# Quantised feed forward of a perceiver: weights prepared in the attention block before, the bias added ahead of the products, tiles turned one ahead

**Trace summary.** The page is one execution under the profiler, slowest core; times in us unless marked ns, Lnnn a source line. Parts: engine busy times, 40 slices in busy tenths (PEclk is TensorE's granted clock), DMA queues, the critical chain, the costliest instruction groups (busy, mean ns, idle before and its releaser), DMA issues. The chain is left out here.

```text
span 2163.8 us, 28411 instructions
## 1 busy us (share of the span) xinstructions
PE 1889.9 (87%) x11709; PEld 981.3 (45%) x11710; DVE 1119.7 (52%) x1343; ACT 916.8 (42%) x1208; POOL 73.7 (3%) x84
## 2 busy tenths in 40 slices
PE   6999999547999599999999999999999998975734
PEld 3344445334566223444443544444444445642522
DVE  3755572134011266555555655545655548974466
ACT  2144447122221211555553555544555535743434
POOL 5000000000200200000000000000000000000000
PEclk9899999777999799999999999999999999987856
DMA  5402321202343200000000000000000000000010
GB/s 161 101 11 69 105 101 41 85 15 90 140 153 95 78 10 20 10 21 11 20 11 20 11 10 20 11 20 11 10 20 11 20 1 1 1 1 15 1 39 20
DMA packets 41889, 86.04 MB, mean 40 GB/s; under 512 B 7144, under 2 KB 26219, under 8 KB 40348
## 3 DMA queue, kind: packets, MB, share of 16 engines
q1 hardware_dynamic: 38780, 64.26, 9.8%
q0 software_dynamic: 2976, 19.93, 2.6%
HBM read 66.74 MB, written 12.06 MB: 36 GB/s over the span
## 5 line engine op out<-in xcount | busy, mean ns | idle before, releaser
L1985 DVE TENSOR_TENSOR a_acc<-a_acc,a_slot 128x1024 f32<-128x1024 f32 x216 | 261.6, 1222 | 351.4 <-ACT a_slot L1901 351.3
L1924 DVE TENSOR_REDUCE a_best_c<-a_duo 128x2 f32<-128x1024 f32 x256 | 301.0, 1220 | 105.0 <-PE a_duo L1756 104.7
L1910 ACT ACTIVATE a_duo<-a_shift 128x1024 f32<-128x1024 f32 x202 | 207.9, 1029 | 126.2 <-DVE a_best_c L1924 118.2
L1901 ACT ACTIVATE a_slot<-a_duo 128x1024 f32<-128x1024 f32 x224 | 217.2, 1021 | 71.1 <-PE a_duo L1766 71.1
L1450 DVE TENSOR_REDUCE b_best<-b_duo 128x2 f32<-128x1024 f32 x128 | 151.2, 1221 | 125.3 <-PE b_duo L1277 125.0
L1728 PE MATMUL a_duo<-a_ctxT,a_wk 128*64 128x512 f32 x896 | 211.0, 594 | 0.0
L1733 PE MATMUL a_duo<-a_wv,a_ctxT 128*64 128x512 f32 x896 | 210.8, 594 | 0.0
L1372 ACT ACTIVATE b_prob<-b_duo 128x1024 f32<-128x1024 f32 x128 | 124.5, 1022 | 117.3 <-PE b_duo L1290 115.9
L1277 PE MATMUL b_duo<-b_kp,b_qp 32*128 32x512 f32 x512 | 133.8, 658 | 9.2 <-ACT b_prob L1372 6.3
L1756 PE MATMUL a_duo<-a_keysB,a_query 64*128 64x512 f32 x512 | 122.9, 600 | 13.2 <-ACT a_keysB L1861 5.6
L1766 PE MATMUL a_duo<-a_query,a_keysA 64*128 64x256 f32 x1024 | 128.1, 389 | 6.1 <-DVE a_duo L1976 5.2
(11 more groups left out here) (365 smaller groups left out, 2133.8 us busy)
## 6 DMA issues: line engine op xcount, KB each, us to landing
a_ctxT<-ctx_t_in SPq DMA_DIRECT2D x32, 512.0 KB, 3.3
b_lead<-ctx_in POOLq DMA_DIRECT2D x8, 1536.0 KB, 6.9
e_win<-L_ffn_W_in_in SPq DMA_DIRECT2D x8, 1024.0 KB, 6.1
b_ctxT<-ctx_t_in SPq DMA_DIRECT2D x8, 512.0 KB, 6.2
b_kp<-b_ku SPq DMA_DIRECT2D x64, 64.0 KB, 2.5
e_wout<-L_ffn_W_out_in SPq DMA_DIRECT2D x8, 512.0 KB, 6.9
b_lead<-mask_1x1xSxS_fk_in POOLq DMA_DIRECT2D x2, 1536.0 KB, 7.4
inputs<-r_zero SPq DMA_DIRECT2D x1, 2560.0 KB, 7.7
```

The costliest lines, as they stand in the source:

```text
L1901: act.activation(probabilities(b, k, at), set_duo(t, at)[:], ACT.Exp).then_inc(probs, 1)
L1910: act.activation(set_duo(t + 1, at)[:], shift[:, at, :], ACT.Copy).then_inc(filled[at], 1)
L1924: dve.tensor_reduce(best_c[:, ch, first + q:first + q + 5:4], item_duo(t, q)[:].rearrange("p (o n) -> p o n", o=2), AX.X, ALU.max).then_in ...
L1985: dve.tensor_tensor(acc[:, at, :], acc[:, at, :], probabilities(b, k, at), ALU.add).then_inc(summed, 1)
```

**Starting point.**

| what | value |
|---|---|
| time, median of three runs | 2159.68 us |
| the profiled execution's own time, its span | 2165.64 us, 2163.8 us |
| granted TensorE clock over the span | 0.936 |
| clock, 2066.0 to 2078.3 / 2078.3 to 2098.3 us | 0.50 / 0.50 |
| clock, 2098.3 to 2130.6 / 2130.6 to 2152.0 / 2152.0 to 2159.0 us | 0.61 / 0.52 / 1.00 |
| self attention block, first transfer issued | 1951.18 us |
| feed forward block, first transfer issued | 2065.31 us |
| bias products on TensorE | 2073.81 to 2078.44 us |
| bias copies on ScalarE (L2892, L2893) | 1.02 and 0.38 us |
| two copies of turned weights (L2899) | 1.94 us |
| square root without a table load (L2895) | 0.21 us |
| largest of the rows (L2935), right behind the squares | 2081.15 to 2083.43 us |
| last loop, turning one tile (L2880), low / high clock | 0.87 / 0.46 us |
| last loop, eviction of a turned tile (L2919) | 1.03 us |
| last loop, product of a tile (L2886), low / high clock | 1.89 / 1.05 us |
| last loop, VectorE per tile (L3007, L3009, L3011; L3003) | 0.81, 0.69, 0.69; 0.48 us |

**Task.**

```python
def weight_quant(w):                       # w1: 1024 x 256, w2: 256 x 1024
    scale = 1.0 / jnp.clip(jnp.mean(jnp.abs(w)), EPS, None)
    return jnp.clip(jnp.round(w * scale), -1, 1) / scale
def activation_quant(x):
    scale = 127.0 / jnp.clip(jnp.max(jnp.abs(x), axis=-1, keepdims=True), EPS, None)
    return jnp.clip(jnp.round(x * scale), -128, 127) / scale
def bitlinear(x, w, b):
    xq, wq = activation_quant(rmsnorm(x)), weight_quant(w)
    return jnp.einsum('bsi,oi->bso', xq, wq) + b
...
x = x + _L1_attn_ref(_layernorm(x), ...)   # self attention, 4 heads, causal
h = gelu(bitlinear(_layernorm(x), w1, b1), approximate=False)
x = x + bitlinear(h, w2, b2)               # x is 4 x 256 x 256: 8 tiles of 128 rows
```

**Change tried.** The loads of the feed forward's weights and biases are issued in the layer norm block ahead of the self attention. Their sums of absolute values come first on VectorE in the self attention block; the mean and the three quantising passes stand there behind the refinement of the root. The quantised weights stay in SBUF. In the feed forward block ScalarE takes the square root behind the first two copies of turned weights. The second bias is added to `x` ahead of the first products' results and no longer ahead of the last loop. In the last loop TensorE turns tile t+1 ahead of tile t's product.

```diff
+class FeedTiles:
...
+    def load(self, sp, w1, b1, w2, b2):
+        sp.dma_start(self.w1[:], w1.rearrange("(k p) n -> p k n", p=P)).then_inc(self.w_in, 16)
+        sp.dma_start(self.w2[:], w2.rearrange("(k p) n -> p k n", p=P)).then_inc(self.w_in, 16)
+        sp.dma_start(self.brow[:, 0:self.F], b1.rearrange("(a n) -> a n", a=1)).then_inc(self.w_in, 16)
+        sp.dma_start(self.brow[:, self.F:], b2.rearrange("(a n) -> a n", a=1)).then_inc(self.w_in, 16)
+
+    def sum_rows(self, dve):
+        dve.wait_ge(self.w_in, 64)
+        for i, w in enumerate((self.w1, self.w2)):
+            dve.tensor_reduce(self.wsum[:, i:i + 1], w[:].rearrange("p k n -> p (k n)"), AX.X, ALU.add,
+                              apply_absolute_value=True).then_inc(self.wstep, 1)
+
+    def sum_partitions(self, pe, ones, bank):
+        pe.wait_ge(self.wstep, 2)
+        pe.matmul(bank, ones[:], self.wsum[:], start=True, stop=True).then_inc(self.summed, 1)
+
+    def quantise(self, dve, bank):
+        dve.wait_ge(self.summed, 1)
+        dve.tensor_scalar(self.mean[:], bank, 1.0 / (self.F * D), 1e-5, ALU.mult, ALU.max).then_inc(self.wstep, 1)
+        dve.wait_ge(self.wstep, 3)
+        dve.reciprocal(self.wscale[:], self.mean[:]).then_inc(self.wstep, 1)
+        dve.wait_ge(self.wstep, 4)
+        flat = [w[:].rearrange("p k n -> p (k n)") for w in (self.w1, self.w2)]
+        for i, f in enumerate(flat):
+            dve.tensor_scalar(f, f, self.wscale[:, i:i + 1], MAGIC, ALU.mult, ALU.add).then_inc(self.wstep, 1)
+        dve.wait_ge(self.wstep, 6)
+        for f in flat:
+            dve.tensor_scalar(f, f, MAGIC, 1.0, ALU.subtract, ALU.min).then_inc(self.wstep, 1)
+        dve.wait_ge(self.wstep, 8)
+        for f, q in zip(flat, (self.q1, self.q2)):
+            dve.tensor_scalar(q[:].rearrange("p k n -> p (k n)"), f, -1.0, None, ALU.max).then_inc(self.wstep, 1)
...
 # self_attention, TensorE
             pe.matmul(outp[:, 0:2], ones[0:1, :], two[:], start=True, stop=True).then_inc(spread, 1)
+            feed.sum_partitions(pe, ones, mixp[:, 0:2])
...
 # self_attention, VectorE
+            feed.sum_rows(dve)
             dve.wait_ge(spread, 1)
...
             refine_root(dve, step, 4, var[:], root[:], tmp)
+            feed.quantise(dve, mixp[:, 0:2])
 
             dve.wait_ge(qkv_kept, NT)
...
 # feed_forward, TensorE
-            pe.wait_ge(w_in, 64)
...
-            pe.wait_ge(wstep, 2)
-            pe.matmul(down[0][:, 0:2], ones[:], wsum[:], start=True, stop=True).then_inc(summed, 1)
-
-            pe.wait_ge(wstep, 10)
...
-            for t in range(NT):
-                pe.wait_ge(hstep, 12 + NT + t + 1)
+            def turn_hidden(t):
+                pe.wait_ge(hstep, 11 + NT + t + 1)
                 if t >= 2:
                     pe.wait_ge(h_kept, t - 1)
                 for f in range(FT):
                     mm = pe.transpose(tp[t % 2][:, f * P:(f + 1) * P], hq[:, t, f * P:(f + 1) * P], identb[:])
                 mm.then_inc(h_turned, 1)
+
+            turn_hidden(0)
+            for t in range(NT):
+                if t + 1 < NT:
+                    turn_hidden(t + 1)
                 pe.wait_ge(h_kept, t + 1)
...
 # feed_forward, ScalarE
-            act.wait_ge(step, 2)
-            act.activation(root[:], var[:], ACT.Sqrt).then_inc(rooted, 1)
             for i in range(4):
+                if i == 2:
+                    act.wait_ge(step, 2)
+                    act.activation(root[:], var[:], ACT.Sqrt).then_inc(rooted, 1)
                 act.wait_ge(w_turned, i + 1)
...
 # feed_forward, VectorE: the wait for the loads, the sums and the quantising steps are gone from here
             dve.wait_ge(b_kept, 1)
+            dve.tensor_tensor(x[:], x[:], b_all[:, F:].unsqueeze(1).broadcast_to([P, NT, D]), ALU.add).then_inc(lifted, 1)
             for t in range(NT):
                 dve.wait_ge(up_made, t + 1)
...
-            dve.tensor_tensor(x[:], x[:], b_all[:, F:].unsqueeze(1).broadcast_to([P, NT, D]), ALU.add).then_inc(hstep, 1)
+            dve.wait_ge(lifted, 1)
```

More of the change, by code:

```diff
@@ L2529, in refine_root, with __init__, sb, sems @@
     dve.tensor_tensor(tmp[:, 3], tmp[:, 1], tmp[:, 0], ALU.mult).then_inc(step, 1)
-def self_attention(c, xn, xnT, norm_w, w_q, w_k, w_v, w_o, gate, log_t, x, ident, ones, tag):
+class FeedTiles:
+    def __init__(self, c, s, tag):
+        def sb(n, shape, dt=F32):
+            return s.enter_context(c.nc.sbuf_tensor(tag + n, shape, dt))
+        F = 1024
+        self.F = F
+        self.w1, self.w2 = sb("w1", [P, F // P, D]), sb("w2", [P, KT, F])
+        self.q1, self.q2 = sb("q1", [P, F // P, D], BF16), sb("q2", [P, KT, F], BF16)
+        self.brow = sb("brow", [1, F + D])
+        self.wsum, self.mean, self.wscale = sb("wsum", [P, 2]), sb("mean", [P, 2]), sb("wscale", [P, 2])
+    def sems(self, c, tag):
+        self.w_in, self.wstep, self.summed = (c.sem(tag + n) for n in ("w_in", "wstep", "summed"))
+    def load(self, sp, w1, b1, w2, b2):
[26 more added lines that the diff above has]
+            dve.tensor_scalar(q[:].rearrange("p k n -> p (k n)"), f, -1.0, None, ALU.max).then_inc(self.wstep, 1)
@@ L2535, in self_attention @@
+def self_attention(c, xn, xnT, norm_w, w_q, w_k, w_v, w_o, gate, log_t, x, feed, ident, ones, tag):
     nc = c.nc
@@ L2786, in _, with feed_forward @@
                                       inv[:, g, :].unsqueeze(2).broadcast_to([P, H, DH]), ALU.mult).then_inc(o_normed, 1)
-def feed_forward(c, xn, w1, b1, w2, b2, x, out, identb, ones, tag):
+def feed_forward(c, xn, feed, x, out, identb, ones, tag):
     nc = c.nc
@@ L2794, in feed_forward @@
     FT = F // P
-    w_in, wstep, summed, step, rooted = (c.sem(tag + n) for n in ("w_in", "wstep", "summed", "step", "rooted"))
+    step, rooted, lifted = (c.sem(tag + n) for n in ("step", "rooted", "lifted"))
     w_turned, w_kept, b_spread, b_kept = (c.sem(tag + n) for n in ("w_turned", "w_kept", "b_spread", "b_kept"))
@@ L2803, in sb @@
             return s.enter_context(nc.sbuf_tensor(tag + n, shape, dt))
-        w1_sb, w2_sb = sb("w1", [P, FT, D]), sb("w2", [P, KT, F])
-        q1, q2 = sb("q1", [P, FT, D], BF16), sb("q2", [P, KT, F], BF16)
+        q1, q2, mean, brow = feed.q1, feed.q2, feed.mean, feed.brow
         w1T, w2T = sb("w1T", [P, KT, F], BF16), sb("w2T", [P, FT, D], BF16)
-        wsum, mean, wscale = sb("wsum", [P, 2]), sb("mean", [P, 2]), sb("wscale", [P, 2])
-        brow, b_all = sb("brow", [1, F + D]), sb("b_all", [P, F + D])
+        b_all = sb("b_all", [P, F + D])
         sq, ms, var, root, tmp = sb("sq", [P, NT, D]), sb("ms", [P, NT]), sb("var", [P, NT]), sb("root", [P, NT]), sb("tmp", [P, 4, NT])
@@ L2826, in _ @@
         def _(sp):
[L2827 to L2830, removed]
             rows = out.rearrange("b s d -> (b s) d").rearrange("(t p) d -> p t d", p=P)
@@ L2922, in _ @@
         def _(dve):
[L2923 to L2927, removed]
             for t in range(NT):
@@ L2935, in _ @@
             dve.tensor_reduce(big[:], xn[:], AX.X, ALU.max, apply_absolute_value=True).then_inc(step, 1)
[L2937 to L2951, removed]
             dve.wait_ge(rooted, 1)
@@ L3096, in perceiver @@
         if 5 in stages:
+            feed = FeedTiles(c, middle, "f_")
             with c.stage(), ExitStack() as s:
-                xn, xnT = normed(s, x, "n4_")
+                feed.sems(c, "f_")
+                xn, xnT = normed(s, x, "n4_", lambda sp: feed.load(sp, a["L1_ffn_w1"], a["L1_ffn_b1"], a["L1_ffn_w2"],
+                                                                   a["L1_ffn_b2"]))
                 self_attention(c, xn, xnT, a["L1_attn_norm_w"], a["L1_attn_Wq"], a["L1_attn_Wk"], a["L1_attn_Wv"],
-                               a["L1_attn_Wo"], a["L1_attn_gate"], a["L1_attn_log_temperature"], x, ident, ones, "s_")
+                               a["L1_attn_Wo"], a["L1_attn_gate"], a["L1_attn_log_temperature"], x, feed, ident, ones, "s_")
         if 6 in stages:
@@ L3103, in perceiver @@
                 xn, _ = normed(s, x, "n5_")
-                feed_forward(c, xn, a["L1_ffn_w1"], a["L1_ffn_b1"], a["L1_ffn_w2"], a["L1_ffn_b2"], x, out,
-                             identb, ones, "f_")
+                feed_forward(c, xn, feed, x, out, identb, ones, "f_")
 _INS = ["x", "ctx_1024", "mask_1x1xSxS2_fk1", "L0_xattn_wq", "L0_xattn_bq", "L0_xattn_wk", "L0_xattn_bk",
```

**Outcome.** New time over old: 0.9882, so faster.

The changed kernel took 2138.89 us (median of 4 runs, 2136.51 to 2143.19) against 2162.55 us for the kernel before (4 runs, 2159.41 to 2167.6): a ratio of 0.9882, 95% interval 0.9857 to 0.9908. The profiled execution took 2136.51 us with a span of 2134.7 us; that of before had 2163.8 us.

A forecast was written before the change was run, and what follows sets the result against it. VectorE and its waits were taken as the bound, with TensorE mostly at half clock there. Front 17.4, bias addition 2.3 and last loop 5.0 sum to 24.7 us, so 2159.7 becomes 2135 us, range 2129 to 2142.

The forecast's parts named there:

- the last loop: Feed forward's last loop: next tile turned first, 2.76 us a tile not 3.86; 27.7 us become 23.7 or 21.0, about 5 gained.
- the attention block would hide the moved work: Self attention block: row sums (2.29, 2.28 us) fit VectorE's 8.87 us wait, other steps (7.6) its 12.85; length kept.
- the 20.6 us: Feed forward's start: squares start about 13.0 us earlier and 7.6 us of quantising go; not all of it comes.
- the front: Feed forward's start until VectorE resumes after the root: at about 2073.6 instead of 2091.03, 17.4 us gained.
- 4.6, 1.4, 1.9 and 0.3 us from 2065.2: Feed forward's start: bias products 4.6 us, bias copies 1.4, two weight copies 1.9, root 0.3; VectorE resumes about 2073.6.
- The bias addition: Feed forward: the 2.29 us addition moves into 5.19 us of idle time before the first product's result; 2.3 us gained.
- the hidden eviction of 1.03 us: Last loop: turning the next tile first hides the eviction in the 3.86 us chain of turning, eviction and product.

**Why the prediction was right, and which term was mis-sized.**

The forecast was 24.7 us less, to 2135 us, in a range of 2129 to 2142. The kernel went from 2162.55 to 2138.89 us, 23.7 us less (ratio 0.9882, interval 0.9857 to 0.9908). In the two profiles, the stretch from the last step of the feed forward's layer norm to the end shrank by 27.15 us. That the medians came within 1.0 us of the forecast gain is in part luck: the last loop gave 2 us more than forecast, and the four runs of each kernel spread over 8.2 and 6.7 us.

**The main cause is the weight preparation that left the feed forward.** It accounts for 17.8 of those 27.15 us. With the weights moved and nothing else but the root's place changed, the kernel took 2146.99 us against 2163.02 (ratio 0.9912, interval 0.9880 to 0.9945), and the refinement of the root came 12.92 us behind the layer norm's last step in place of 30.71. Two shares add up to it: with the transfers alone issued early the refinement came at 22.28 us, so the wait for the transfers was worth 8.4 us, and the sums and quantising on VectorE another 9.4 us, with 1.8 us that the new place of the root costs already taken off.

**That the attention block would hide the moved work** held. VectorE's two waits there went from 8.87 and 12.85 us to 2.32 and 5.22 us and did not vanish, and from the block's first transfer to the next layer norm's last step it took 0.35 us more.

**That not all of the 20.6 us would come, because ScalarE now works its copies ahead of the root,** held: VectorE idled 2.60 us ahead of the refinement (3.2 were forecast), and the front gained 17.8 us where 17.4 were forecast. The forecast's own terms, 4.6, 1.4, 1.9 and 0.3 us from 2065.2, add up to 2073.4 and not to the 2073.6 that it went on with, which would have made the gain 17.6. With the root put back ahead of the two weight copies the refinement came 1.83 us sooner, and the first product's result was sooner by as much. So this one part of the change costs, in the traces, 1.8 us of what the rest brings. The page "ScalarE: Activation LUTs" of the Trainium skill, section "Table sets: the hidden batching unit", says that cheap functions such as copy are in every table set; the trace agrees, as the root behind the copies took 0.23 us with no table load ahead of it. The place of the root matters by ScalarE's queue alone.

**The bias addition** was forecast at 2.3 us and brought 2.2: it lies in the wait for the first product, of which 2.92 us are left. Two kernels that differ in nothing else show it too, at 2.3 us.

**The last loop is the term that was mis-sized.** The prediction put a tile at 2.76 us of TensorE at the low clock or 2.68 us of VectorE, and took about 5 us, between 4.0 gained at the low clock and 6.7 at the high one. It gives no working from the price of a tile to its loops of 23.7 and 21.0 us; by its own prices, a turning, an eviction, seven tiles and a product are 23.1 and 21.3 us. Measured are 6.95 us gained, from 27.71 to 20.76. In the new order VectorE sets a pace of 2.57 us a tile (0.73 + 0.71 + 0.69 + 0.39 us with the overlap of neighbours in the chain of waits, and 0.05 us between them), and only one or two products fell on the low clock.

The reason for that gain was also only half right. The prediction ascribed it to the hidden eviction of 1.03 us. At 2.4 GHz that eviction costs almost nothing. With the old order, in which a tile is turned and multiplied before the next is turned, and TensorE kept busy by added products until 0.6 us before the loop, the granted clock held at 1.00, a tile took 2.61 us and the loop 21.06 us, 0.3 us more than in the new order. The old order pays at 1.2 GHz, where a tile takes 3.86 us, and it pays for as many tiles as the clock stays low: 22.7, 26.5, 27.7 and 30.2 us in profiles with one, four, five and seven products at 1.89 us in place of 1.05. What the new order brings is thus that a slow TensorE stays nearly hidden behind VectorE: 20.76 and 20.75 us in the two profiles, with one and with two products at 1.91 us. At one product at the low clock the old order took 22.7 us, 2 us more than the new. The other 5 us lie in four more slow tiles of the kernel before. Whether the new order also makes the clock rise sooner is not shown: the old order gave as early a rise in one of the five profiles in which its loop began at the low clock. The page "TensorE: Matmul & The Clock Gate" of the Trainium skill, section "Loop structure matters more than you think", says that whether the products stay warm "is determined by your loop nest". The traces agree in part: with one loop nest, the old order, the clock stayed up all through when TensorE had idled 0.6 us ahead of the loop, and where it had idled 10.9 to 14.1 us the loop began at the low clock and gave one to seven products at 1.89 us. In these profiles the nest alone did not settle it.

In the times the loop's share is less certain than in the traces. With only the last loop's order put back the kernel took 2145.48 us, ratio 0.9914 (0.9894 to 0.9933), beside 0.9882 (0.9857 to 0.9908) for the change; the two intervals overlap, and the distance of 0.3% is about the size that the traces show (5.7 us of 2163). A clock that stays low for all eight tiles of the new order did not occur in a profile, so what the loop takes then stays open. An estimate from the rows: TensorE needs 0.87 + 1.89 = 2.76 us a tile and VectorE 2.57, so eight tiles would cost some 1.5 us more.

**What to carry to other kernels.**

Weight preparation that needs no result of the layer before it belongs in an earlier stage, where the engine that does it waits: look for an idle time there that is longer than the work, and count the wait for the transfer and the work as two gains. Before giving an engine work ahead of a small result that another engine waits for, follow its queue in program order; here two copies ahead of a 0.2 us root cost 1.8 us. Where TensorE comes out of a long idle time into a short chain turn, evict, multiply, put the next turn in front of the product. Here the loop then took 20.8 us in both profiles, where the old order took 21.1 to 30.2 us by the number of products at the low clock; at full clock the new order is worth only 0.3 us in 21.

**What the runs showed of the hardware that had not been expected.**

- The clock in one and the same loop varied from profile to profile. The old order (turn a tile, multiply it, then turn the next) had four, five and seven products at the low clock in kernels whose TensorE had idled 10.9 to 14.1 us ahead of it, and only one in the kernel with just the loads moved, where it had idled 13.1 us, as in the kernel before with its five.
- In the old order behind 8.5 us of added products, TensorE's clock stayed at 0.99 through an idle 3.4 us and was at 0.51 for the first 17.5 us of the loop, although TensorE was then busy for 12.0 of them. With the idle time cut to 0.6 us it was 1.00 for all 21.7 us, with waits of 1.12 us in each tile.
- Ahead of all that the changes touch, the same code came to its end at different times: the last addition of the block ahead of the self attention's layer norm started between 1934.17 and 1939.93 us in the eight profiles, a spread of 5.8 us. Stretches measured from a common instruction agreed better: from the last step of the feed forward's layer norm to the refinement of the root it was 12.92 or 12.93 us in all five kernels that share this front. So parts of the change of 2 us could be read from the traces and not from the times.
